# Single value groups, query and key projection units in two halves, router logits in three parts

## Chip, cores and metric

One core of one Trainium2 chip runs one program. The metric is the device time of that program in microseconds (us), lower is better. The engines are named as in the profile: PE (TensorE matmuls), PEld (its weight loads), DVE (VectorE), ACT (ScalarE), POOL (GpSimd) and SP (SyncE, here a queue of DMA issues).

## The reference

A pre-norm transformer layer over x of 8 batches, 1024 tokens and 256 features, all in float32:

```python
x = x + attn(layernorm(x))      # 16 heads of 16 features, causal mask, softmax
x = x + ffn(layernorm(x))       # router over 8 experts, 2 chosen for each token
# ffn: logits = rmsnorm(x) * router_scale @ router_w ; top 2 of softmax, renormalised
#      out = sum over the 2 experts of combine * (gelu(x @ g0.T) * (x @ g1.T)) @ linear
```

Attention is `softmax(q k^T / 4) v`; the feed-forward part has 512 hidden units in each expert.

## The kernel before

The program has two blocks. The first does attention, both norms and the routing for all eight batches; the second (L1411 on) runs the experts over 136 lists of rows and isn't touched.

In the first block the 16 heads of a batch are taken two at a time, so that a batch has eight **slots** s = 0 to 7, and a slot has twelve **steps** u = 0 to 11. One step of PE is, in this order:

- a **score piece** for the next slot (`max_scores`, L1233, with a mask product L1236 on the diagonal): raw scores of two heads, up to 512 columns each. DVE takes the row maxima from it (`reduce_piece`, L814).
- an **exponent piece** for this slot (`shifted_scores`, L1246): scores with the maximum already subtracted. ACT writes its exponential into one of four `probs` buffers (L652), and POOL zeroes the masked half of each diagonal tile (L558). Key tiles 0 to 3 have two such pieces each (steps 0 to 7), key tiles 4 to 7 one each (steps 8 to 11).
- **value groups** as `VALUES_AT` says (`values`, L1284): exponentials of one key tile times the values, summed up in OB. These matmuls use the array in column tiles of 32 (128*32 in the trace), all others here in 128 columns. A group of key tile kt waits for ACT's exponentials and POOL's mask of that tile. The widest quarter of the array gets 512, 512, 384, 384, 256, 256, 128 and 128 columns for kt = 0 to 7 (`query_runs`).
- in some steps the turned output of the slot before (`turn_output`, L1292, u = 3), and work "beside": for the batch before the output projection (L1194, `add`, slots 1 to 4 at u = 2), the turned rows and router logits (slot 6); for the batch to come the turned x, the query and key projection (`project_split`, L1174, slots 2 and 4) and the value projection (L1185, slots 3 and 5).

Each of these pieces but the value groups takes the next of three PSUM buffers, the **ring**, in the order in which `slot_uses` lists them. PE may fill a buffer when the engine that reads it (ACT or DVE) has taken the use three places earlier. The engines run in the order of the code; nothing is scheduled while it runs. As score and exponent pieces alternate, an exponent piece at u waits for DVE's maxima of the score piece at u - 1, and a score piece waits for ACT's exponentials of two pieces back, unless another use stands between.

A projection unit fills a whole buffer (two halves of 512 columns, f = 0 and 1). ACT copies both halves to the high part (L635), DVE then subtracts to get the low part (L792), DVE's count frees the buffer, and SP stores the parts (L398), which later slots load as rows of Q and K. Where a sequence's uses aren't a multiple of three, the ring would shift from batch to batch; `assert len(full) % 3 == 0` forbids it.

The touched names are `VALUES_AT` (L205), `SPLIT_AT` (L210), `LOGITS_AT` (L246), `split_high`, `split_low`, `project_split`, `logits`, `router_logits` and `store_split`.

Of the kernel before, what the change touches and what calls it, by code (L numbers as in the profile page):

```python
# [13 lines left out]
P = 128  # L14
# [6 lines left out]
E = 8  # L21
# [36 lines left out]
def preln_attention_then_routed_ffn(  # L58
# [35 lines left out]
    with ExitStack() as ctx:  # L94
# [110 lines left out]
        VALUES_AT = {1: (6, 7), 5: (0, 1), 9: (2, 3), 11: (4, 5)}  # L205
# [4 lines left out]
        SPLIT_AT = {(2, 1): 0, (2, 4): 1, (4, 1): 2, (4, 4): 3}  # L210
# [35 lines left out]
        LOGITS_AT, RANK_AT = {(6, 6 + m): m for m in range(HALF)}, (7, 8)  # L246
# [49 lines left out]
        first = [(name, n) for name in ("xturn", "qk", "v") for n in range(HALF)]  # L296
# [12 lines left out]
        final += [("logits", m) for m in range(HALF)] + [("rank", 0)]  # L309
# [54 lines left out]
        with nc.Block() as block:  # L364

            @block.sync
            def _(sp):
# [24 lines left out]
                def store_split(b, n):  # L392

                    which, half = n % 2, n // 2
                    hold(s_low, b * 4 + n + 1)
# [13 lines left out]
                def slot(b, s, before, behind):  # L409
# [18 lines left out]
                    if behind:  # L428
                        for (at, u), n in SPLIT_AT.items():
                            if at == s:  # L430
                                store_split(b + 1, n)
# [45 lines left out]
                sp.wait_ge(s_dve, Use(B, None, None, "logits", HALF - 1).taken)  # L477
# [141 lines left out]
            def _(act):  # L619
# [78 lines left out]
                for n in range(4):  # L698
                    split_high(Use(0, None, None, "qk", n), 0, n)
# [14 lines left out]
            def _(dve):  # L714
# [72 lines left out]
                def split_low(use, b, n):  # L787

                    dve.wait_ge(s_high, DC * (b * 4 + n + 1))
                    for f in range(DC):  # L790
                        high, low = staged[n % 2]
                        last = dve.scalar_tensor_tensor(  # L792
                            out=low[:, f], in0=use.bank[:, f * 512:(f + 1) * 512],
                            scalar=qk_bias[:, n % 2 * DC + f:n % 2 * DC + f + 1], in1=high[:, f].bitcast(F32),
                            op0=ALU.add, op1=ALU.subtract)
                    last.then_inc(s_dve, 1)
                    dve.wait_ge(s_dve, use.taken)
                    dve.sem_inc(s_low, 1)
# [93 lines left out]
                def logits(use, m):  # L892
                    tiles = slice(2 * m, 2 * m + 2)
                    dve.wait_ge(s_filled, use.filled)
                    dve.tensor_tensor(R["logits"][:, :, tiles], use.bank[:, 0:2 * E].rearrange("p (t e) -> p e t", e=E),
                                      V1["w"][:, tiles].unsqueeze(1).to_broadcast([P, E, 2]), ALU.mult).then_inc(s_dve, 1)
                    if m == HALF - 1:
                        dve.wait_ge(s_dve, use.taken)
# [154 lines left out]
                for n in range(4):  # L1053
# [21 lines left out]
                for m in range(HALF):  # L1075
# [57 lines left out]
            def _(pe):  # L1133
# [33 lines left out]
                def project_split(use, n):  # L1167

                    free(use)
                    which, half = n % 2, n // 2  # L1170
                    for f in range(DC):
# [26 lines left out]
                def router_logits(use, m):  # L1198
                    pe.wait_ge(use.free_sem, use.free)
                    for r in range(2):  # L1200
                        t = 2 * m + r
                        for c in range(DC):
                            last = pe.matmul(use.bank[:, r * E:(r + 1) * E], turned_all[:, c, t * P:(t + 1) * P],
# [91 lines left out]
                def beside(b, s, u, before, behind):  # L1295
# [13 lines left out]
                    if behind and split_at(s, u) is not None:  # L1309
                        n = split_at(s, u)  # L1310
                        if n % 2 == 0:
                            pe.wait_ge(s_act, Use(b, flags, s - 1, "xturn", n + 1).taken)
# [8 lines left out]
                    if before and (s, u) in LOGITS_AT:  # L1321
                        m = LOGITS_AT[s, u]
                        pe.wait_ge(s_act, Use(b, flags, s, "hturn", m).taken)
# [39 lines left out]
                for n in range(4):  # L1363
                    pe.wait_ge(s_act, Use(0, None, None, "xturn", n // 2 * 2 + 1).taken)
# [26 lines left out]
                for m in range(HALF):  # L1391
                    pe.wait_ge(s_act, Use(B, None, None, "hturn", m).taken)
# [221 lines left out]
```

## Time and profile before

| | |
|---|---|
| median of 3 runs | 2584.56 us (2579.21 to 2591.58) |
| the profiled execution | 2587.13 us, span 2585.4 us |
| busy PE, DVE, ACT, POOL | 2272.5, 1352.0, 971.0, 662.0 us |
| mean granted clock of PE | 0.953 of full speed |
| eight batches of slots | from 77.1 us to about 1790 us |
| experts | from about 1853 us to the end |

Busy time of PE is modelled at its ends and an average over stages with different limits. In the attention block what counts is where PE stands still and which engine ends that wait. In the rows of the timeline a wait stands in brackets with its length and its releaser, and xN means that N like instructions were merged.

### The profile page before, as it was taken

How to read it: one execution, taken by the hardware profiler on the slowest of the kernel's cores; microseconds unless marked ns; L12 is line 12 of the kernel's file. 1: busy time of each engine (PE TensorE's matmuls, PEld its weight loads, DVE VectorE, ACT ScalarE, POOL GpSimd, SP SyncE). 2: the span in 40 equal slices, each digit the busy share in tenths (PEclk: the TensorE clock that was granted, in tenths of full speed). 3: DMA queues.
4: the chain of work that ended last, by engine and by line, in shares of the span. 5: the costliest groups of instructions: out<-in, count | busy, mean ns of one | idle time of the engine just before them, and what ended most of it. 6: DMA issues, size and time to landing. Idle time of an engine off the chain costs nothing. (4 is left out here: it accounts for less than half of the span.)

```text
span 2585.4 us, 43969 instructions
## 1 busy us (share of the span) xinstructions
PE 2272.5 (88%) x14272; PEld 1559.0 (60%) x14273; DVE 1352.0 (52%) x2766; ACT 971.0 (38%) x1483; POOL 662.0 (26%) x979
## 2 busy tenths in 40 slices
PE   5888888888888988888888888887399999999998
PEld 3555555555555555555555555555288888888877
DVE  4655656755665675665567566564523222322222
ACT  1344444444444444444444444344122222222222
POOL 3111211222132132122213213224322223222322
PEclk9799999999999989999999999897699999999999
DMA  5132223223223222322321332224233333333332
GB/s 179 42 93 68 55 74 104 58 94 98 59 71 111 86 63 91 99 70 68 115 71 53 103 113 97 56 67 159 83 49 49 48 50 48 50 49 49 49 48 37
DMA packets 122737, 195.74 MB, mean 76 GB/s; under 512 B 14400, under 2 KB 80576, under 8 KB 121824
## 3 DMA queue, kind: packets, MB, share of 16 engines
q1 hardware_dynamic: 94512, 158.92, 20.6%
q0 software_dynamic: 25776, 33.84, 7.8%
q8 instruction: 90, 1.47, 0.2%
q10 hardware_dynamic: 2304, 1.05, 0.1%
q14 instruction: 55, 0.45, 0.1%
HBM read 99.11 MB, written 94.64 MB: 75 GB/s over the span
## 5 line engine op out<-in xcount | busy, mean ns | idle before, releaser
L814 DVE TENSOR_REDUCE maxima<-ring 128x2 f32<-128x1024 f32 (+3 forms) x768 | 724.7, 955 | 325.9 <-PE ring L1236 204.7
L652 ACT ACTIVATE shared<-ring 128x1024 f32<-128x1024 f32 (+2 forms) x576 | 507.4, 881 | 561.5 <-PE ring L1246 508.3
L1233 PE MATMUL ring<-KT,QT 96*128 96x512 f32 (+3 forms) x1536 | 487.8, 401 | 86.1 <-DVE maxima L814 68.1
L1246 PE MATMUL ring<-QT,KT 100*128 100x512 f32 (+3 forms) x1536 | 470.2, 389 | 96.0 <-DVE maxima L814 90.0
L558 POOL TENSOR_SCALAR_AFFINE_SELECT shared<-shared 128x256 f32<-128x256 f32 x384 | 156.3, 407 | 981.2 <-ACT shared L652 980.4
L1233 PEld LDWEIGHTS ring<-KT,QT 96*128 96x128 f32 x1536 | 257.4, 197 | 221.4 <-DVE maxima L814 93.0
L1246 PEld LDWEIGHTS ring<-QT,KT 100*128 100x128 f32 x1536 | 249.0, 195 | 181.5 <-DVE maxima L814 152.8
L1436 POOL DMA_INDIRECT out<-rows x136 | 211.2, 1553 | 523.4 <-DVE rows L1504 498.1
L1284 PE MATMUL OB<-shared,arena 128*32 128x256 f32 (+2 forms) x3840 | 295.4, 411 | 0.2 <-POOL shared L558 0.2
L1497 DVE TENSOR_TENSOR work<-work,ring 128x512 f32<-128x512 f32 x136 | 93.5, 687 | 367.9 <-PE ring L1548 364.1
L1564 PE MATMUL ring<-shared,work 128*128 x1088 | 263.4, 385 | 2.7 <-issue 1.9
L1546 PE MATMUL ring<-high_w,x_high 128*128 x544 | 248.1, 456 | 2.2 <-DVE x_low L1490 2.2
L1464 ACT ACTIVATE work<-OB 128x512 f32<-128x512 f32 x136 | 81.3, 597 | 445.0 <-PE OB L1555 445.0
L1548 PE MATMUL ring<-high_w,x_low 128*128 x544 | 215.3, 396 | 0.0
L1547 PE MATMUL ring<-low_w,x_high 128*128 x544 | 215.2, 396 | 0.0
L1564 PEld LDWEIGHTS ring<-shared,work 128*128 128x128 f32 x1088 | 195.9, 190 | 30.1 <-issue 5.2
L1284 PEld LDWEIGHTS OB<-shared,arena 128*32 128x32 f32 x3840 | 116.6, 114 | 146.9 <-issue 86.7
L652 ACT ACTIVATE work<-ring 128x256 f32<-128x256 f32 (+1 forms) x192 | 114.6, 597 | 221.3 <-PE ring L1246 218.7
L1236 PE MATMUL ring<-later_key,identb 128*128 128x128 bf16 x1024 | 151.3, 231 | 0.0
L1504 DVE TENSOR_SCALAR rows<-ring,rows 128x256 f32<-128x256 f32 x136 | 65.8, 484 | 145.7 <-DMA out<-rows 100.2
L558 POOL TENSOR_SCALAR_AFFINE_SELECT work<-work 128x256 f32<-128x256 f32 x128 | 52.8, 412 | 344.4 <-ACT work L652 343.8
L539 POOL DMA_INDIRECT routed<-rows,slot_index x120 | 123.4, 1028 | 25.2 <-issue 24.6
(167 smaller groups left out, 2397.2 us busy)
## 6 DMA issues: line engine op xcount, KB each, us to landing
split_qk<-shared SPq DMA_DIRECT2D x96, 512.0 KB, 3.8
QT<-split_qk SPq DMA_DIRECT2D x64, 384.0 KB, 3.9
KT<-split_qk SPq DMA_DIRECT2D x128, 192.0 KB, 4.5
rows<-routed SPq DMA_DIRECT2D x136, 129.0 KB, 2.1
arena<-x SPq DMA_DIRECT2D x16, 512.0 KB, 4.7
shared<-x SPq DMA_DIRECT2D x8, 1024.0 KB, 7.0
out<-shared SPq DMA_DIRECT2D x8, 1024.0 KB, 6.4
shared<-gate_w SPq DMA_DIRECT2D x4, 1024.0 KB, 5.2
```

Of the source, the lines that this page charges most:

```text
L558: pool.affine_select(out=diagonal, in_=diagonal, compare_op=ALU.is_ge, fill=0.0, base=0, pattern=[[0, 2], [1, P]], channel_multiplier=-1). ...
L652: act.activation(probs[kt % 4][:, :, lo:hi], scores_pair(use.bank, hi - lo), ACT.Exp, scale=float(HD) ** -0.5).then_inc(s_act, 1)
L814: dve.tensor_reduce(maxima[:, :, qt, piece], scores, AX.X, ALU.max).then_inc(s_dve, 1)
L1233: last = pe.matmul(use.bank[:, j * 512:j * 512 + n], QT[par][0:ROWS, qt * P:(qt + 1) * P], KT[par][j][0:ROWS, lo:hi], start=True, stop=not ...
L1236: last = pe.matmul(use.bank[:, j * 512 + n - P:j * 512 + n], identb[:], later_key[:], start=False, stop=True)
L1246: last = pe.matmul(use.bank[:, j * 512:j * 512 + hi - lo], KT[par][j][0:SCORED, kt * P:(kt + 1) * P], QT[par][0:SCORED, lo:hi], start=True ...
L1284: last = pe.matmul(OB[par][q:q + 32, first * P:end * P], V[par][:, kt, j], tiles, start=(kt == 0), stop=(kt == (7, 6)[half]))
L1436: pool.indirect_dma_start(out_rows[:, :], bass.IndirectOffsetOnAxis(ap=xe[:, r, D:D + 1].bitcast(I32), axis=0), ye[:, r, 0:D], None, bound ...
L1546: pe.matmul(summed, x_high[:, c, r % 2], high, start=(c == 0), stop=False)
L1547: pe.matmul(summed, x_high[:, c, r % 2], low, start=False, stop=False)
L1548: last = pe.matmul(summed, x_low[:, c, r % 2], high, start=False, stop=(c == DC - 1))
L1564: last = pe.matmul(down_banks[r % 2][:, 0:D], actT[:, r % 2, c * P:(c + 1) * P], w, start=(c == 0), stop=(c == HC - 1))
```

## The change

Three tables change, and the functions that follow them. The value groups, four pairs of two key tiles, become eight single ones, each placed two steps or more behind its exponent piece. A projection unit becomes two half units, each with a ring buffer of its own (only the first 512 columns of it) and its own count on ACT and DVE; they stand at u = 1, 2, 4, 5 of slots 2 and 4. The router logits of a batch are made in three parts of 2, 4 and 2 tiles, where four parts of 2 stood. A full batch then has 240 ring uses for 237, both multiples of three. No matmul, copy or DMA is added or taken away but for the logits' one DVE instruction.

```diff
-        VALUES_AT = {1: (6, 7), 5: (0, 1), 9: (2, 3), 11: (4, 5)}
+        VALUES_AT = {0: (6,), 1: (7,), 3: (0,), 5: (1,), 7: (2,), 9: (3,), 10: (4,), 11: (5,)}
-        SPLIT_AT = {(2, 1): 0, (2, 4): 1, (4, 1): 2, (4, 4): 3}
+        SPLIT_AT = {(2, 1): 0, (2, 2): 1, (2, 4): 2, (2, 5): 3, (4, 1): 4, (4, 2): 5, (4, 4): 6, (4, 5): 7}
-        LOGITS_AT, RANK_AT = {(6, 6 + m): m for m in range(HALF)}, (7, 8)
+        LOGITS_AT, RANK_AT = {(6, 6): 0, (6, 8): 1, (6, 9): 2}, (7, 8)
+        LOGIT_TILES = ((0, 2), (2, 6), (6, 8))
...
-                def project_split(use, n):
+                def project_split(use, part):
 
                     free(use)
+                    n, f = part // DC, part % DC
                     which, half = n % 2, n // 2
-                    for f in range(DC):
-                        features = slice(which * D + f * P, which * D + (f + 1) * P)
-                        for c in range(DC):
-                            last = pe.matmul(use.bank[:, f * 512:(f + 1) * 512], wqkv[:, c, features],
-                                             xT_all[:, c, half * 512:(half + 1) * 512],
-                                             start=(c == 0), stop=(c == DC - 1))
+                    features = slice(which * D + f * P, which * D + (f + 1) * P)
+                    for c in range(DC):
+                        last = pe.matmul(use.bank[:, 0:512], wqkv[:, c, features],
+                                         xT_all[:, c, half * 512:(half + 1) * 512],
+                                         start=(c == 0), stop=(c == DC - 1))
                     last.then_inc(s_filled, 1)
...
-                def split_high(use, b, n):
+                def split_high(use, b, part):
 
-                    if not isinstance(b, int) or b or n >= 2:
+                    n, f = part // DC, part % DC
+                    if f == 0 and (not isinstance(b, int) or b or n >= 2):
                         act.wait_ge(s_split[n % 2], 48 * (2 * b + n // 2))
                     act.wait_ge(s_filled, use.filled)
-                    for f in range(DC):
-                        act.activation(staged[n % 2][0][:, f], use.bank[:, f * 512:(f + 1) * 512], ACT.Identity,
-                                       bias=qk_bias[:, n % 2 * DC + f:n % 2 * DC + f + 1]).then_inc(s_high, 1)
+                    act.activation(staged[n % 2][0][:, f], use.bank[:, 0:512], ACT.Identity,
+                                   bias=qk_bias[:, n % 2 * DC + f:n % 2 * DC + f + 1]).then_inc(s_high, 1)
```

`split_low` on DVE is cut in the same way, and `store_split` waits for both halves.

**PE at the end of a slot.** The first place is steps 10 and 11 of slot 2 on PE, and the first score piece of slot 3. The names are: KT and QT, the rows of K and Q; a row `ring<-KT,QT` is a score piece, `ring<-QT,KT` an exponent piece, `OB<-` a value group. Lines of the changed kernel are three higher. Before:

```order
L1246 MATMUL ring<-QT_63,KT_0_57 128x256 [waits ring_read_by_scalar]
L1246 MATMUL ring<-QT_63,KT_1_58 128x256
L1233 MATMUL ring<-KT_0_53,QT_61 128x512 [waits ring_read_by_scalar]
L1233 MATMUL ring<-KT_1_54,QT_61 128x512
L1246 MATMUL ring<-QT_63,KT_0_57 128x128 [waits ring_read_by_vector]
L1246 MATMUL ring<-QT_63,KT_1_58 128x128
L1284 MATMUL OB<-shared,arena 32x256 [waits probs_masked,ring_read_by_scalar]
L1284 MATMUL OB<-shared,arena 32x256 x3
L1284 MATMUL OB<-shared,arena 32x128 [waits probs_masked,ring_read_by_scalar]
L1284 MATMUL OB<-shared,arena 32x128
L1284 MATMUL OB<-shared,arena 32x256 x2
L1233 MATMUL ring<-KT_0_53,QT_61 128x512 [waits ring_read_by_scalar]
```

and now:

```order
L1249 MATMUL ring<-QT_63,KT_0_57 128x256 [waits ring_read_by_scalar]
L1249 MATMUL ring<-QT_63,KT_1_58 128x256
L1287 MATMUL OB<-shared,arena 32x256 [waits probs_masked,ring_read_by_scalar]
L1287 MATMUL OB<-shared,arena 32x256 x3
L1236 MATMUL ring<-KT_0_53,QT_61 128x512 [waits ring_read_by_scalar]
L1236 MATMUL ring<-KT_1_54,QT_61 128x512
L1249 MATMUL ring<-QT_63,KT_0_57 128x128 [waits ring_read_by_vector]
L1249 MATMUL ring<-QT_63,KT_1_58 128x128
L1287 MATMUL OB<-shared,arena 32x128 [waits probs_masked,ring_read_by_scalar]
L1287 MATMUL OB<-shared,arena 32x128
L1287 MATMUL OB<-shared,arena 32x256 x2
L1236 MATMUL ring<-KT_0_53,QT_61 128x512 [waits ring_read_by_scalar]
```

Before, both groups (key tiles 4 and 5) stand behind the exponent piece of 128 columns; now group 4 stands ahead of the last score piece, between the pieces of step 10 and those of step 11.

**PE at a projection unit.** The second place is steps 1 and 2 of slot 2 on PE. `ring<-shared` of 128x512 is the projection, that of 128x256 the output projection of the batch before. One row of each score piece is left out at its start. Before:

```order
L1174 MATMUL ring<-shared 128x512 [waits ring_read_by_scalar]
L1174 MATMUL ring<-shared 128x512 x3
L1233 MATMUL ring<-KT_0_59,QT_64 128x256 [waits ring_read_by_vector]
L1236 MATMUL ring<-later_key,identb 128x128 x2
L1246 MATMUL ring<-QT_63,KT_0_57 128x384 [waits ring_read_by_scalar]
L1246 MATMUL ring<-QT_63,KT_1_58 128x384
L1194 MATMUL ring<-shared 128x256 [waits ring_read_by_vector]
L1194 MATMUL ring<-shared 128x256 x3
L1233 MATMUL ring<-KT_0_59,QT_64 128x128 [waits ring_read_by_vector]
```

and now:

```order
L1177 MATMUL ring<-shared 128x512 [waits ring_read_by_scalar]
L1177 MATMUL ring<-shared 128x512
L1236 MATMUL ring<-KT_0_59,QT_64 128x256 [waits ring_read_by_vector]
L1239 MATMUL ring<-later_key,identb 128x128 x2
L1249 MATMUL ring<-QT_63,KT_0_57 128x384 [waits ring_read_by_scalar]
L1249 MATMUL ring<-QT_63,KT_1_58 128x384
L1177 MATMUL ring<-shared 128x512 [waits ring_read_by_vector]
L1177 MATMUL ring<-shared 128x512
L1197 MATMUL ring<-shared 128x256 [waits ring_read_by_vector]
L1197 MATMUL ring<-shared 128x256 x3
L1236 MATMUL ring<-KT_0_59,QT_64 128x128 [waits ring_read_by_scalar]
```

Before, four matmuls stood together and the output projection waited for DVE to take their buffer. Now two stand in step 1 and two in step 2, and it's the second half that stands three uses behind the first, and waits for DVE.

## Rows read from the trace of the kernel before

**Rows 1.** Busy time by stretch (stretch, its length, engines, clock, DMA): six middle batches, last batch, experts.

```profile
283.30:1590.20 1306.90, 1145.07 (x8055) 714.70 (x8054) 831.89 (x1746) 565.12 (x798) 298.75 (x584) 0.96 0.28 84
...
1590.20:1790.00 199.80, 171.83 (x1275) 107.59 (x1273) 112.54 (x243) 98.42 (x131) 64.57 (x115) 0.95 0.26 77
...
1853.10:2585.40 732.30, 719.54 (x3536) 590.22 (x3536) 209.70 (x408) 199.93 (x408) 211.21 (x136) 0.99 0.30 48
```

**Rows 2.** Waits of PE in those six batches, 283.3 to 1590.2 us.

```profile
PE ring L1246 <- DVE maxima L814: 74.6, 152, 1.3
PE ring L1233 <- DVE maxima L814: 44.7, 78, 1.3
PE ring L1194 <- DVE shared L792: 25.0, 12, 2.1
```

**Rows 3.** Timeline of one batch, end of slot 2 (steps 10, 11, then 0).

```profile
1014.73 0.41 POOL L558 TENSOR_SCALAR_AFFINE_SELECT shared<-shared 128x256 f32<-128x256 f32 x1
1014.94 0.40 PE L1246 MATMUL ring<-QT,KT 100*128 100x256 f32 x2
...
1015.14 2.36 DVE L814 TENSOR_REDUCE maxima<-ring 128x2 f32<-128x1024 f32 x2 [1.39 <-PE ring L1233]
1015.18 0.64 PE L1233 MATMUL ring<-KT,QT 96*128 96x512 f32 x2
...
1016.42 0.44 PE L1246 MATMUL ring<-QT,KT 100*128 100x128 f32 x2 [0.60 <-DVE maxima L814]
...
1016.78 1.07 PE L1284 MATMUL OB<-shared,arena 128*32 128x256 f32 x16
...
1017.78 0.73 PE L1233 MATMUL ring<-KT,QT 96*128 96x512 f32 x2
```

**Rows 4.** Timeline of the same slot, steps 1 to 3: the first projection unit.

```profile
987.36 0.73 PE L1246 MATMUL ring<-QT,KT 100*128 100x512 f32 x2 [0.32 <-DVE maxima L814]
...
988.02 0.42 PE L1284 MATMUL OB<-shared,arena 128*32 128x128 f32 x8
...
988.58 3.70 PE L1174 MATMUL ring<-shared 128*128 128x512 f32 x8
991.72 0.80 PE L1233 MATMUL ring<-KT,QT 96*128 96x256 f32 x2
...
992.38 1.26 ACT L635 ACTIVATE shared<-ring,qk_bias 128x512 fp32r<-128x512 f32 x2 [3.17 <-PE ring L1174]
992.46 0.60 PE L1246 MATMUL ring<-QT,KT 100*128 100x384 f32 x2
...
993.68 1.41 DVE L792 SCALAR_TENSOR_TENSOR shared<-ring,qk_bias,shared 128x512 fp32r<-128x512 f32 x2 [5.51 <-ACT shared L635]
...
995.14 3.55 PE L1194 MATMUL ring<-shared 128*128 128x256 f32 x8 [2.08 <-DVE shared L792]
...
998.92 0.71 PE L1246 MATMUL ring<-QT,KT 100*128 100x512 f32 x2
```

**Rows 5.** The same slot, steps 4 to 7: the second projection unit.

```profile
1001.68 3.60 PE L1174 MATMUL ring<-shared 128*128 128x512 f32 x8
...
1006.21 1.92 PE L1284 MATMUL OB<-shared,arena 128*32 128x512 f32 x20
...
1008.14 0.50 PE L1233 MATMUL ring<-KT,QT 96*128 96x256 f32 x2
...
1009.25 0.44 PE L1246 MATMUL ring<-QT,KT 100*128 100x128 f32 x2 [0.48 <-DVE maxima L814]
...
1009.85 0.73 PE L1246 MATMUL ring<-QT,KT 100*128 100x512 f32 x2
```

**Rows 6.** Three further waits of score pieces: step 3 of slot 2, step 8 of slots 7 and 0.

```profile
1000.69 0.73 PE L1233 MATMUL ring<-KT,QT 96*128 96x512 f32 x2 [0.51 <-DVE maxima L814]
...
1366.91 0.76 PE L1233 MATMUL ring<-KT,QT 96*128 96x512 f32 x2 [1.25 <-DVE maxima L814]
...
1391.02 0.95 PE L1233 MATMUL ring<-KT,QT 96*128 96x512 f32 x2 [0.98 <-DVE maxima L814]
```

More of the change, by code:

```diff
@@ L295, in preln_attention_then_routed_ffn @@
         SEQUENCES, COUNTS, ENDINGS = {}, {}, {}
-        first = [(name, n) for name in ("xturn", "qk", "v") for n in range(HALF)]
+        first = [(name, n) for name, many in (("xturn", HALF), ("qk", 2 * HALF), ("v", HALF)) for n in range(many)]
         first += [("max", c) for c in range(STEPS)] + [("next", c) for c in range(AHEAD)] + [("qm", 0)]
@@ L308, in preln_attention_then_routed_ffn @@
         final = [("o", 0)] + [(name, m) for name in ("aturn", "add", "hturn") for m in range(HALF)]
-        final += [("logits", m) for m in range(HALF)] + [("rank", 0)]
+        final += [("logits", m) for m in range(len(LOGIT_TILES))] + [("rank", 0)]
         FINAL, FINAL_COUNTS, _ = count_uses(
@@ L428, in slot @@
                     if behind:
-                        for (at, u), n in SPLIT_AT.items():
-                            if at == s:
-                                store_split(b + 1, n)
+                        for (at, u), part in SPLIT_AT.items():
+                            if at == s and part % DC == DC - 1:
+                                store_split(b + 1, part // DC)
                 def sequence(b, before, behind):
@@ L476, in _ @@
                 load_linear(2)
-                sp.wait_ge(s_dve, Use(B, None, None, "logits", HALF - 1).taken)
+                sp.wait_ge(s_dve, Use(B, None, None, "logits", len(LOGIT_TILES) - 1).taken)
                 load_gates(2, 1, 4, 8)
@@ L697, in _ @@
                     copy_to(xT_all, Use(0, None, None, "xturn", m), m)
-                for n in range(4):
+                for n in range(4 * DC):
                     split_high(Use(0, None, None, "qk", n), 0, n)
@@ L892, in logits @@
                 def logits(use, m):
-                    tiles = slice(2 * m, 2 * m + 2)
+                    first, end = LOGIT_TILES[m]
+                    tiles = slice(first, end)
                     dve.wait_ge(s_filled, use.filled)
-                    dve.tensor_tensor(R["logits"][:, :, tiles], use.bank[:, 0:2 * E].rearrange("p (t e) -> p e t", e=E),
-                                      V1["w"][:, tiles].unsqueeze(1).to_broadcast([P, E, 2]), ALU.mult).then_inc(s_dve, 1)
-                    if m == HALF - 1:
+                    dve.tensor_tensor(R["logits"][:, :, tiles],
+                                      use.bank[:, 0:(end - first) * E].rearrange("p (t e) -> p e t", e=E),
+                                      V1["w"][:, tiles].unsqueeze(1).to_broadcast([P, E, end - first]), ALU.mult)\
+                        .then_inc(s_dve, 1)
+                    if m == len(LOGIT_TILES) - 1:
                         dve.wait_ge(s_dve, use.taken)
@@ L1052, in _ @@
                     normalise_x(t, Use(0, None, None, "xturn", t // 2 - 1).filled if t >= 2 else None)
-                for n in range(4):
+                for n in range(4 * DC):
                     split_low(Use(0, None, None, "qk", n), 0, n)
@@ L1074, in _ @@
                     rms_step(i)
-                for m in range(HALF):
+                for m in range(len(LOGIT_TILES)):
                     logits(Use(B, None, None, "logits", m), m)
@@ L1199, in router_logits @@
                     pe.wait_ge(use.free_sem, use.free)
-                    for r in range(2):
-                        t = 2 * m + r
+                    first, end = LOGIT_TILES[m]
+                    for t in range(first, end):
                         for c in range(DC):
-                            last = pe.matmul(use.bank[:, r * E:(r + 1) * E], turned_all[:, c, t * P:(t + 1) * P],
+                            last = pe.matmul(use.bank[:, (t - first) * E:(t - first + 1) * E], turned_all[:, c, t * P:(t + 1) * P],
                                              router[:, c], start=(c == 0), stop=(c == DC - 1))
@@ L1362, in _ @@
                     turn_x(Use(0, None, None, "xturn", m), 0, m)
-                for n in range(4):
-                    pe.wait_ge(s_act, Use(0, None, None, "xturn", n // 2 * 2 + 1).taken)
+                for n in range(4 * DC):
+                    pe.wait_ge(s_act, Use(0, None, None, "xturn", n // HALF * 2 + 1).taken)
                     project_split(Use(0, None, None, "qk", n), n)
```

29 lines of the change are left out of this document (14 added, 15 removed).

## The prediction

> **What bounds the kernel now.** I read the busy time by stretch first [rows 1]. Six middle batches take 1306.9 us, 217.8 each; PE is busy for 1145.07 of them (88%), DVE for 831.89 (64%), ACT and POOL for less. The experts (732 us) are PE at full clock and aren't touched. So the change must find its time where PE stands still in the slots, 1306.9 - 1145.1 = 162 us in six batches or 27 in each, and in the time at half clock: the mean granted clock is 0.96, so about 8% of the 1306.9 us, 105 us, ran at 1.2 GHz.
>
> Who ends PE's waits stands in the list of waits [rows 2]: exponent pieces (L1246) wait for DVE's maxima 74.6 us in 152 waits, about 0.5 each, score pieces (L1233) for the same 44.7 us, and the output projection (L1194) 25.0 us in 12 waits, 2.08 each, two in a batch. Those are 144 of the 162. DVE isn't full; it's late for single pieces, since with three buffers PE gets only two uses ahead.
>
> The timeline shows the pattern. At the end of slot 2 [rows 3] PE starts a 512-column score piece at 1015.18, and its exponent piece at 1016.42 only, after a wait of 0.60 for DVE, which is still at work on the score piece before. Directly behind that wait two value groups stand, which need no ring buffer. In step 1 [rows 4] the exponent piece waits 0.32 with the groups behind it again. In step 2 of the same slot PE has filled a whole buffer with the projection, ACT takes 1.26 us and DVE 1.41 one after the other, and the output projection, three uses later, waits 2.08.
>
> **Single value groups: what one more group costs.** No matmul is added, but there are four more switches between matmuls of 128 and of 32 columns' width in a slot, 32 in a batch. Two groups of 128 columns (256 in all) take 0.56 from their start to the next piece (988.02 to 988.58) [rows 4], two of 256 (512 in all) take 1.00 (1016.78 to 1017.78) [rows 3]. That is 0.44 for 256 columns and 0.12 fixed; groups 0 and 1 with 1024 columns should then take 1.88 and take 1.93 (1006.21 to 1008.14) [rows 5]. Entering costs about 0.10: an exponent piece of 128 columns lasts 0.36 until a group starts, one of 256 columns 0.24 until a score piece starts [rows 3]. The score piece behind a group is slower, 0.73 for 0.64 [rows 3], so 0.09 more. One more group costs 0.31 us, if nothing covers it. The Trainium skill, "TensorEngine Tiling (Array Packing)", Key Properties, says that a change of the tiling mode drains TensorE; the rows agree. By that rule alone, with no wait covered, the 32 added groups would cost 10 us a batch.
>
> **What each moved group covers.** The price ahead is its columns (0.22, 0.44, 0.66, 0.88 for 128, 256, 384, 512) plus 0.31; the columns come off at the old place.
> - Group 6 to u = 0: +0.53, less the wait of 0.32 [rows 4], less 0.22 at u = 1. Nothing, in every slot.
> - Group 4 to u = 10: +0.75, less the wait of 0.60, less 0.44, and 0.09 for a piece that no longer starts after a wait [rows 3]: -0.38. In seven slots, with about -0.2 in slot 0: -2.9 a batch.
> - Group 0 to u = 3: +1.19, less 0.51 for the wait of the next score piece, where DVE is held up by the output projection [rows 6], less 0.88: -0.2 in the slots with such a wait (five), nothing in two, +0.3 in slot 5: -0.7.
> - Group 2 to u = 7: +0.97, less 0.66. In slots 7 and 0, where DVE has router or norm work beside, the waits of 1.25 and 0.98 at step 8 [rows 6] take all of 0.97: -0.66 each. In the other six small waits cover part of the 0.31; I take +0.1 each (bounds 0 and 0.31): together -0.7.
>
> Sum -4.3 us a batch. Bounds: +9.9 if nothing is covered, and about -8 if the waits that remain in slots 0, 1 and 7 shrink too. Each group keeps two steps between its exponent piece and itself. POOL's mask of tile 5 ends at 1015.14 in a slot in which POOL also issues scatters [rows 3]; group 5 will start about 1016.2 there (1016.78 + 0.44, less some 1.0 gained from u = 7 on), so a microsecond is left. ACT's waits for free `probs` buffers get no later, since each group comes at its old step or before.
>
> **Projection in halves.** Before, from the unit's start to the exponent piece of step 3: 988.58 to 998.92, 10.34 us [rows 4]. Of these 1.6 are half clock: the output projection's 8 matmuls of 256 columns take 3.55, though 8 of 512 columns took 3.70 just before. Now: half unit 1.57 (half of 991.72 - 988.58), score piece 0.74, exponent piece. The half's matmuls end 1.8 after its start; ACT takes 0.63, DVE 0.70, with 0.1 between: the buffer is free at 3.3, while PE is through with both pieces at 2.9. So the second half waits about 0.4, PE takes another 1.57 for it, and the output projection follows at once (its buffer was DVE's 512-column score piece, free by 4.0). 6.9 us for 8.7 at full clock: -1.8 in each of two slots, and -1.6 once for the clock, which the 2.08 brought down in one of the two: -5.2.
>
> The second unit [rows 5] has no such wait now: 1001.68 to the exponent piece at 1009.85 is 8.17, with one wait of 0.48. In halves, with group 0 gone from there, the second half starts at 4.0 and its matmuls end at 5.8; ACT and DVE free it at 7.3, and step 7's score piece, three uses on, is ready at 6.2. It waits 1.1, and the exponent piece starts at 8.05. Without the new wait it would be 8.17 - 0.88 = 7.3: +0.75 twice, +1.5. Projection in all: -3.7 a batch. The DMAs are the same 12 a batch, and what they write is loaded two slots later; a half unit's delay of 2 us is hidden by the next slot of 25.
>
> **The rest.** Router logits: same matmuls, one DVE instruction and one ring use fewer in slot 6: nothing that I count. Clock: 105 us at half speed cost PE at most 52, 8.7 a batch; 1.6 is counted. With the long waits (2.08, 1.25, 0.98) shorter, I take another 1.5.
>
> **Sum.** -4.3 - 3.7 - 1.5 = -9.5 a batch, -57 for six. Batch 0 has nearly the same waits: -8. The last has no projection and fewer of the waits: -4. In the start, the last half's ACT and DVE parts end 0.63 + 0.70 earlier: -1.3. Together -70. The profiled execution took 2587.1 us (span 2585.4 and 1.7 around it), 2.5 above the median of 2584.56; on the scale of the median the forecast is 2514 us, for itself 2490 to 2540.
>
> **Rivals.**
> - *The clock stays up.* The waits that bring PE down to 1.2 GHz vanish nearly all, and of the 7.1 us a batch left at half clock all but one come back: -15 a batch, 2478 us. For it: the 2.08 waits, each a candidate. Against: single waits of up to 1.3 us for DVE's maxima [rows 2], of which I cover a part only. So 0.15. The Trainium skill, "TensorE: Matmul & The Clock Gate", section on depth-cycling through PSUM, says that a PE which idles shortly between groups of matmuls falls back and forth between its two clocks; by that the shorter waits would go on costing.
> - *Covered waits come back.* A group ahead delays the next score piece, so DVE gets it later and the next exponent piece waits as long as before. Then the groups' sum is nothing or a little worse, projection gives -3.7 a batch: 2557 us. For it: DVE ends 119 of the waits' 144 us. Against: DVE is 36% idle, and at 1015.14 it had itself waited 1.39 for PE [rows 3]. 0.2.
> - *Nothing moves*: what halves give (-26) is paid by half of the switches' cost: within 0.5% of 2584. 0.1.
> - *Slower: the switches aren't covered.* 32 groups by 0.31 cost 9.9 a batch, 79 in all, less 26: 2637 us. It decides once the groups cover under some 6 us of waits a batch, where I count 14; a late mask on POOL in the four slots with scatters would do it. 0.07.
>
> The likeliest has 0.48. What a measurement tells from no change is about 0.5%, 13 us. Faster by more: 0.82; within: 0.10; slower: 0.08. The range reaches from the first rival to the second and a little beyond: 2468 to 2566.
>
> **What the profile after would show.** PE's waits by kind: the output projection's 25.0 us for DVE gone, a new wait of the second half (about 0.4) and of step 7's score piece (about 1.1) behind it; exponent pieces waiting under 35 us in six batches for 74.6; a middle batch 208 us long; the mean clock 0.97 or more; eight group starts in a slot, each entered 0.1 late and followed by a 0.73 us piece. I'm wrong if value groups (L1287 now) themselves wait for POOL or ACT, if waits for DVE stay above 110 us, or if a switch costs more than 0.31.

## The result and the profile after

The changed kernel takes 2519.86 us (median of 4 runs, 2518.45 to 2527.41); the kernel before takes 2584.88 (4 runs, 2579.21 to 2591.58). The ratio is 0.9732, 95% interval 0.97 to 0.9763: 65 us faster, where the forecast was 2514 us and 70. The profiled execution took 2519.93 us, of which the span is 2518.2.

Busy time by stretch of the changed kernel, the columns as in [rows 1]: six middle batches; the last batch and what follows it, up to the first matmul of the experts; the experts.

```profile
278.10:1529.40 1251.30, 1150.32 (x8056) 680.96 (x8055) 838.01 (x1741) 576.67 (x798) 299.00 (x584) 0.99 0.29 88
1529.40:1784.80 255.40, 183.99 (x1328) 112.33 (x1328) 157.24 (x346) 109.27 (x140) 98.67 (x143) 0.85 0.31 99
1784.80:2518.20 733.40, 720.93 (x3536) 590.60 (x3536) 209.88 (x408) 200.17 (x408) 211.22 (x136) 0.99 0.31 47
```

The last two stretches of the kernel before, between the same places of the code:

```profile
1590.20:1853.90 263.70, 183.64 (x1330) 119.21 (x1328) 156.19 (x348) 107.76 (x140) 98.61 (x143) 0.84 0.30 96
1853.90:2585.40 731.50, 719.49 (x3536) 590.16 (x3536) 209.70 (x408) 199.93 (x408) 211.21 (x136) 0.99 0.30 47
```

Against [rows 1] the six batches are 55.6 us shorter (208.55 each for 217.8). The start and batch 0 gave 5.2 us (278.1 for 283.3), the last batch with what follows it 8.3. The experts, whose code isn't touched, took 1.9 us longer. PE's idle time in six batches fell from 161.8 to 101.0 us. That alone is 61 us; busy PE rose by 5 although the clock went from 0.96 to 0.99. I take the rise for the 32 added switches a batch, which stand in busy rows; that isn't shown, as it wasn't counted apart.

Waits of PE in those six batches (engine, line, releaser: us in all, times, longest); line numbers are three higher than in [rows 2].

```profile
PE ring L1249 <- DVE maxima L814: 43.1, 89, 1.5
PE ring L1236 <- DVE maxima L814: 27.5, 49, 1.1
PE ring L1236 <- DVE shared L793: 11.6, 12, 1.0
PE ring L1177 <- DVE shared L793: 10.3, 12, 0.9
PE ring L1225 <- DVE maxima L814: 4.8, 6, 0.9
PE ring L1236 <- DVE shared L804: 1.1, 6, 0.2
```

Exponent pieces wait 43.1 us for 74.6, score pieces 27.5 for 44.7, the output projection not at all for 25.0. New are score pieces behind a half unit (L1236, 12 times 0.97), half units themselves (L1177, 12 times 0.86) and a small piece of turned shifts (L1225, 6 times 0.8). No value group (L1287) is in the list.

Timeline of slot 2 of the same batch, steps 0 to 3, which answers to [rows 4]: first half unit, score piece, ACT's and DVE's parts, exponent piece, second half, output projection.

```profile
951.63 1.98 PE L1177 MATMUL ring<-shared 128*128 128x512 f32 x4
...
953.05 0.80 PE L1236 MATMUL ring<-KT,QT 96*128 96x256 f32 x2
...
953.72 0.69 ACT L636 ACTIVATE shared<-ring,qk_bias 128x512 fp32r<-128x512 f32 x1 [1.23 <-PE ring L1177]
...
953.79 0.59 PE L1249 MATMUL ring<-QT,KT 100*128 100x384 f32 x2
...
954.44 0.75 DVE L793 SCALAR_TENSOR_TENSOR shared<-ring,qk_bias,shared 128x512 fp32r<-128x512 f32 x1 [2.60 <-ACT shared L636]
...
955.24 1.99 PE L1177 MATMUL ring<-shared 128*128 128x512 f32 x4 [0.86 <-DVE shared L793]
...
957.06 1.89 PE L1197 MATMUL ring<-shared 128*128 128x256 f32 x8
...
959.06 0.71 PE L1249 MATMUL ring<-QT,KT 100*128 100x512 f32 x2
```

The stretch that took 10.34 us in [rows 4] takes 7.43 (951.63 to 959.06). The 2.08 us wait is gone, and the output projection takes 1.89 us for 3.55: PE is at 2.4 GHz here. In its place stands a wait of 0.86.

The same slot, steps 6 to 9, and the end of the slot, which answer to [rows 5] and [rows 3].

```profile
969.67 0.44 PE L1236 MATMUL ring<-KT,QT 96*128 96x128 f32 x2 [0.96 <-DVE shared L793]
...
970.51 0.73 PE L1249 MATMUL ring<-QT,KT 100*128 100x512 f32 x2 [0.27 <-DVE maxima L814]
...
971.96 1.22 PE L1236 MATMUL ring<-KT,QT 96*128 96x512 f32 x2
...
978.49 0.75 PE L1287 MATMUL OB<-shared,arena 128*32 128x256 f32 x8
...
979.17 0.73 PE L1236 MATMUL ring<-KT,QT 96*128 96x512 f32 x2
...
979.75 0.34 PE L1249 MATMUL ring<-QT,KT 100*128 100x128 f32 x2
```

At 979.75 the exponent piece of 128 columns follows the score piece at once; in [rows 3] it waited 0.60. Group 4, ahead of that score piece, is what gives DVE the time. At 969.67 the score piece of step 7 waits 0.96 for DVE's half, and 2.3 us later a score piece of 512 columns takes 1.22 us for 0.73, so PE is at 1.2 GHz. In six batches of this trace PE runs at half clock for 34.1 us in 7 stretches, each of which begins 1.5 to 2.5 us behind one of the 12 waits of this kind; in the kernel before it was 95.6 us in 25 stretches.

### The profile page after: what moved, and what is told of

Its sections match the earlier page's. It is cut to its first block and busy times, and to the rows that moved or that the text cites. A ratio compares the mean times of both kernels' runs of the same rounds, so it can differ in the third digit from the quotient of the medians.

```text
span 2518.2 us, 43989 instructions
## 1 busy us (share of the span) xinstructions
PE 2284.8 (91%) x14272; PEld 1514.0 (60%) x14273; DVE 1361.1 (54%) x2758; ACT 986.0 (39%) x1483; POOL 662.4 (26%) x979
## 3 DMA queue, kind: packets, MB, share of 16 engines
q8 instruction: 90, 1.47, 0.3%
## 5 line engine op out<-in xcount | busy, mean ns | idle before, releaser
L1236 PE MATMUL ring<-KT,QT 96*128 96x512 f32 (+3 forms) x1536 | 507.6, 414 | 66.1 <-DVE maxima L814 43.3
L1236 PEld LDWEIGHTS ring<-KT,QT 96*128 96x128 f32 x1536 | 250.3, 196 | 226.7 <-issue 95.4
L1287 PE MATMUL OB<-shared,arena 128*32 128x256 f32 (+2 forms) x3840 | 307.4, 397 | 0.0
L1287 PEld LDWEIGHTS OB<-shared,arena 128*32 128x32 f32 x3840 | 98.2, 109 | 125.8 <-issue 89.6
L1177 PE MATMUL ring<-shared 128*128 128x512 f32 x256 | 127.2, 624 | 12.3 <-DVE shared L793 12.3
```

The costliest lines, as they stand in the source:

```text
L1236: last = pe.matmul(use.bank[:, j * 512:j * 512 + n], QT[par][0:ROWS, qt * P:(qt + 1) * P], KT[par][j][0:ROWS, lo:hi], start=True, stop=not ...
L1287: last = pe.matmul(OB[par][q:q + 32, first * P:end * P], V[par][:, kt, j], tiles, start=(kt == 0), stop=(kt == (7, 6)[half]))
```

## The experiments

Step times below are medians over six middle batches, from the timeline, of those steps that ran at full clock, each counted from the start of its exponent piece to the start of the next one; the time at half clock is counted apart, from the same traces. A trace is of one execution: those of group2_back, last_half_later and logits_bunched took 2546.95, 2532.67 and 2550.8 us, 10.5 to 14 us more than their medians, so their time at half clock is probably high for these kernels. Twelve kernels were run. All ratios are to the kernel before, on the same chip.

### The two halves of the change, alone

`values_only` is the kernel before with the new table of value groups; `halves_only` is the changed kernel with the old one.

```diff
# values_only, against the kernel before
-        VALUES_AT = {1: (6, 7), 5: (0, 1), 9: (2, 3), 11: (4, 5)}
+        VALUES_AT = {0: (6,), 1: (7,), 3: (0,), 5: (1,), 7: (2,), 9: (3,), 10: (4,), 11: (5,)}
# halves_only, against the changed kernel
-        VALUES_AT = {0: (6,), 1: (7,), 3: (0,), 5: (1,), 7: (2,), 9: (3,), 10: (4,), 11: (5,)}
+        VALUES_AT = {1: (6, 7), 5: (0, 1), 9: (2, 3), 11: (4, 5)}
```

> Only the eight single value groups; projection in whole buffers, four logit parts. The prediction's terms give -4.3 us a batch and some of the clock: about -38 us (0.985 of before), output projection's 2.08 us waits still there. Rival 'covered waits come back': 0.998 to 1.002. Rival 'the halves carry it all': 1.00, and the halves alone 0.973. Rival 'the clock carries it': the granted clock of six middle batches stays at 0.96 and the time at 0.995 or more.

> Only projection in halves and logits in three parts; value groups in pairs as before. The prediction's terms: -5.2 + 1.5 a batch, where the +1.5 came from group 0 having left; with the pairs in place the second unit should cost about +0.5, so -4.5 a batch and -32 us (0.988). If parts add up, the two parts' gains make 65 us. Rival 'halves carry it all': 0.973. If half-clock time in the middle batches (95.6 us before, 34.1 after) falls already here to under 50 us, the clock's share belongs to the halves.

Measured: values_only 2555.57 us, 0.9873 (0.9847 to 0.99), 33 us faster than before; halves_only 2588.2 us, 0.999 (0.9973 to 1.0007), about 3 us where 32 were expected, and not clear of nothing. Together they are 0.9732, about 69 us on this chip's base of 2590.61: the parts don't add up. Waits of PE in six batches of values_only:

```profile
PE ring L1246 <- DVE maxima L814: 47.1, 94, 1.1
PE ring L1233 <- DVE maxima L814: 27.0, 48, 1.0
PE ring L1194 <- DVE shared L792: 25.2, 12, 2.1
PE ring L1233 <- DVE shared L792: 10.5, 12, 0.9
```

and of halves_only:

```profile
PE ring L1249 <- DVE maxima L814: 71.6, 154, 1.3
PE ring L1236 <- DVE maxima L814: 43.0, 77, 1.2
PE ring L1236 <- DVE shared L793: 11.6, 12, 1.0
PE ring L1177 <- DVE shared L793: 10.2, 12, 0.9
```

The waits for the maxima are the value groups' work alone, and the 25 us of the output projection the halves'. The fourth row of values_only is one that the prediction didn't have: with group 0 gone from step 5, the whole second unit makes a score piece wait 0.87 too. So the halves' new wait behind the second unit costs only where group 0 still stands there. At full clock, the halves on top of the old table change steps 4 to 8 of slot 2 from 11.00 to 11.88 us (+0.88), on top of the new one from 12.22 to 12.25; steps 0 to 3 gain 1.24 and 1.22 in each of slots 2 and 4. Halves and three logit parts together are worth 0.4 us a batch alone and 2.5 with the groups. The logit parts were not tried alone; what slot 6, where nothing else differs, holds of this is 0.2 us a batch lost without the groups and 0.1 gained with them. At full clock the whole change is worth 4.5 us a batch; most of the rest of the 65 us is the clock. Six batches of each:

```profile
284.60:1561.30 1276.70, 1157.95 (x8056) 687.21 (x8055) 835.75 (x1747) 571.76 (x798) 299.46 (x584) 0.98 0.28 86
```

```profile
278.50:1586.50 1308.00, 1154.43 (x8056) 720.68 (x8055) 833.27 (x1740) 571.27 (x798) 299.36 (x584) 0.95 0.28 84
```

values_only (first) spends 8.5 us a batch at half clock, halves_only (second) 19.9, before 15.9, the changed kernel 5.7. What halves_only gained at full clock it gave back there.

### One moved group, one more switch

`group4_only` moves group 4 alone; `one_more_switch` moves nothing between steps: at u = 9 group 2 is called just ahead of the exponent piece and group 3 just behind it, so that only the number of switches grows, by one in a slot.

```diff
# group4_only, against the kernel before
-        VALUES_AT = {1: (6, 7), 5: (0, 1), 9: (2, 3), 11: (4, 5)}
+        VALUES_AT = {1: (6, 7), 5: (0, 1), 9: (2, 3), 10: (4,), 11: (5,)}
# one_more_switch, against the kernel before
+                            if u == 9:
+                                values(g, par, 2, Use(b, flags, s, "exp", pieces_done(2) - 1).taken)
...
+                                if kt == 2:
+                                    continue
```

> Only group 4 moved from step 11 to step 10, all else before. By the terms -0.38 in seven slots of each of eight batches, -23 us, 0.991; step 11's exponent piece (0.60 us of wait in each slot before) waits no longer. If covered waits come back elsewhere: 1.000, with waits of DVE's maxima still near 119 us in six batches.

> The kernel before with group 2 put ahead of step 9's exponent piece instead of behind it, group 3 stays behind it: same matmuls, one more change between 128 and 32 columns in each of 64 slots, and no wait of PE of more than some tenths there to cover it. If a switch costs 0.31 us: +20 us, 1.008. If it costs about 0.18 (what the traces of before and after leave over, once waits and clock are taken out): +11 us, 1.004. If nothing: 1.000.

Measured: group4_only 2566.45 us, 0.9895 (0.9872 to 0.9918), 24 us, of which its full-clock steps hold 2.4 a batch (0.40 to 0.43 at step 11 of slots 1 to 5, nothing there in slot 6). one_more_switch 2593.73 us, 1.0016 (0.9998 to 1.0035), below both prices of its expectation; by the time alone, no cost isn't ruled out. PE's waits in its six batches:

```profile
PE ring L1246 <- DVE maxima L814: 71.4, 152, 0.9
PE ring L1233 <- DVE maxima L814: 41.3, 76, 1.2
```

Against [rows 2] they are 6.6 us shorter in six batches, 1.1 a batch. Eight switches by 0.31 less 1.1 is 1.4; the steps at full clock show +1.1 a batch, with steps 8 and 9 giving 0.33 to 0.34 in slots 1, 3 and 6, 0.17 to 0.18 in slots 2 and 4, and steps 8 and 9 of slot 7 missing. So the steps bear the price of a switch out, if slightly above 0.31. The total hardly moves because this kernel had 1.7 us a batch less at half clock than before, worth nearly the rest.

### Group 2 back to step 9, last half unit at step 8

From the step times two edits should have improved on the changed kernel: group 2 back beside group 3 (it had cost 1.8 us a batch), and the last half unit away from step 7's score piece.

```diff
# group2_back, against the changed kernel
-        VALUES_AT = {0: (6,), 1: (7,), 3: (0,), 5: (1,), 7: (2,), 9: (3,), 10: (4,), 11: (5,)}
+        VALUES_AT = {0: (6,), 1: (7,), 3: (0,), 5: (1,), 9: (2, 3), 10: (4,), 11: (5,)}
# last_half_later, against the changed kernel
-        SPLIT_AT = {(2, 1): 0, (2, 2): 1, (2, 4): 2, (2, 5): 3, (4, 1): 4, (4, 2): 5, (4, 4): 6, (4, 5): 7}
+        SPLIT_AT = {(2, 1): 0, (2, 2): 1, (2, 4): 2, (2, 8): 3, (4, 1): 4, (4, 2): 5, (4, 4): 6, (4, 8): 7}
```

`both` has both edits; `halves_late_pairs` is last_half_later with the old table of value groups.

> The changed kernel with group 2 put back beside group 3 at step 9 (seven places, three added switches in a slot). Theory from the steps at full clock: group 2 at step 7 costs about 1.8 us a batch, since its switch is covered in slots 0 and 7 alone: -14 us, 0.968 of before, 0.994 of the changed kernel. Prediction's term (it gains 0.7 a batch): +6 us, 0.9755. If smoothness itself (each group single) keeps the clock up: half-clock time in six batches rises above the changed kernel's 34 us and the gain is gone.

> The changed kernel with the second unit's second half at step 8 of slots 2 and 4 instead of step 5. Theory: the wait of step 7's score piece (0.97, with 0.27 behind it) is what remains of the projection, and every half-clock stretch of the six batches follows it. It goes: -1.2 in each of two slots and up to 34 us of half clock, -15 to -30 us in all, 0.962 to 0.967 of before. Rival (the wait moves on to step 9 or 10, where DVE has 1024-column maxima): 0.973.

> Both of the two: group 2 back at step 9 and the last half at step 8. If they add up: 0.957 to 0.962 of before. If step 9 with two groups and the half unit one step ahead crowd one place, DVE goes idle there and the sum falls short by 5 us or more.

> Value groups in pairs as in the kernel before; projection in halves, the last half at step 8. Halves alone with the last at step 5 measured 0.999: -1.24 us in steps 0 to 3 of two slots and +0.88 in steps 4 to 8, and more half clock. Theory: the second unit ate what the first gave. Without its wait: -1.2 twice a batch and nothing or little against it, less half clock than 95 us in six batches: 0.985 to 0.990. Rival (halves gain only together with single value groups): 0.997 to 1.001.

Measured: group2_back 2536.43 us, 0.9797 (0.976 to 0.9835); last_half_later 2520.0, 0.9734 (0.9704 to 0.9763); both 2541.67, 0.9821 (0.9784 to 0.9858); halves_late_pairs 2573.57, 0.9936 (0.9909 to 0.9963). The first three are no better than the changed kernel (0.9732, 0.97 to 0.9763, on another chip), two of them worse by the medians. Their steps don't explain it, as all three are faster at full clock. There group2_back is about 1.5 us a batch faster than the changed kernel: 2.1 in the steps that can be compared, less 0.65 for step 9 of slot 6, which never ran at full clock there and costs that much in `both`. last_half_later gains 1.0 us a batch where 2.4 were expected. The wait of step 7's score piece is gone, but the score piece of step 10 now waits 1.01 for DVE's maxima, as the rival had it. In slot 2 of one batch:

```profile
349.86 0.73 PE L1236 MATMUL ring<-KT,QT 96*128 96x512 f32 x2 [1.01 <-DVE maxima L814]
```

`both` got a new cost besides, 1.47 and 0.9 us at step 11 of slots 2 and 4, and is 0.3 us a batch faster. halves_late_pairs lies between its theory (0.985 to 0.990) and its rival (0.997 to 1.001): the halves do gain without single value groups, 1.7 us a batch at full clock, once the last half is out of the way. Six batches of group2_back:

```profile
275.20:1563.40 1288.20, 1192.41 (x8056) 714.62 (x8053) 836.90 (x1741) 572.41 (x798) 299.18 (x584) 0.94 0.28 86
```

PE is idle for 95.8 us, 5 less than in the changed kernel, and busy for 42 us more with the same matmuls, at a clock of 0.94 for 0.99: 26.2 us a batch at half clock for 5.7. Of the 26.2 us, 18.2 lie in slots 6 and 7, where the changed kernel has none: the router logits are made in slot 6, steps 6 to 11. That stretch in the changed kernel (first fence, one batch; all six are 13.90 us at 1.00) and in the longest of group2_back's (the others take 15.7 to 18.2):

```profile
446.70:460.60 13.90, 13.49 (x116) 9.60 (x116) 8.12 (x17) 6.31 (x11) 4.58 (x10) 1.00 0.00 1
```

```profile
1515.00:1534.30 19.30, 18.93 (x117) 13.19 (x114) 7.75 (x16) 6.14 (x11) 4.61 (x10) 0.66 0.01 2
```

The timeline of group2_back shows where the clock falls (L1206 are the logits, matmuls of 8 columns, L1145 the turned rows):

```profile
1517.83 0.60 PE L1145 MATMUL ring<-ident,rows 128*128 128x128 f32 x4
...
1519.16 0.73 PE L1249 MATMUL ring<-QT,KT 100*128 100x512 f32 x2 [0.28 <-ACT work L653]
1519.74 2.18 PE L1206 MATMUL ring<-router,shared 128*128 128x8 f32 x16
1521.78 1.20 PE L1236 MATMUL ring<-KT,QT 96*128 96x512 f32 x2
```

and in the changed kernel the same place, with group 2 in it:

```profile
449.68 0.86 PE L1287 MATMUL OB<-shared,arena 128*32 128x256 f32 x16
450.46 0.66 PE L1145 MATMUL ring<-ident,rows 128*128 128x128 f32 x4
450.87 0.71 PE L1236 MATMUL ring<-KT,QT 96*128 96x512 f32 x2
...
451.90 1.92 PE L1206 MATMUL ring<-router,shared 128*128 128x8 f32 x16
453.68 0.71 PE L1236 MATMUL ring<-KT,QT 96*128 96x512 f32 x2
```

Ahead of the fall at 1521.78 stands no wait but one of 0.28 us, and a block of 16 small matmuls, 2.18 us long. The changed kernel has the same block, without the wait and with group 2 between the pieces in front of it, and keeps its clock. Group 2 at step 7 costs its switch in the other slots and helps here. A block of 16 isn't needed: with the logits in four parts of eight matmuls, the stretch falls in five of six batches of group4_only, where no group stands at step 7, and in none of values_only, where group 2 does (groups 6 and 0 differ too). One batch of each:

```profile
453.50:469.00 15.50, 15.00 (x116) 10.79 (x116) 8.25 (x18) 6.20 (x11) 4.58 (x10) 0.89 0.00 1
...
456.60:470.60 14.00, 13.56 (x116) 9.72 (x115) 8.25 (x18) 6.31 (x11) 4.59 (x10) 1.00 0.00 1
```

last_half_later doesn't touch slot 6, and still the same stretch falls in some of its batches and not in others:

```profile
445.10:462.00 16.90, 16.81 (x117) 11.85 (x116) 7.75 (x16) 6.29 (x11) 4.60 (x10) 0.75 0.01 2
871.60:885.50 13.90, 13.47 (x117) 9.59 (x114) 8.16 (x17) 6.26 (x11) 4.59 (x10) 1.00 0.00 1
```

### The logits spread or bunched

If the logits' small matmuls bring the clock down, their arrangement should decide. `logits_spread` makes the three parts 2, 3 and 3 tiles, at steps 6, 8 and 10; `logits_bunched` makes them 1, 1 and 6 tiles at the old steps. `group2_back_logits_spread` and `last_half_logits_spread` are the kernels above with the spread logits.

```diff
# logits_spread, against the changed kernel
-        LOGITS_AT, RANK_AT = {(6, 6): 0, (6, 8): 1, (6, 9): 2}, (7, 8)
-        LOGIT_TILES = ((0, 2), (2, 6), (6, 8))
+        LOGITS_AT, RANK_AT = {(6, 6): 0, (6, 8): 1, (6, 10): 2}, (7, 8)
+        LOGIT_TILES = ((0, 2), (2, 5), (5, 8))
# logits_bunched, against the changed kernel
-        LOGIT_TILES = ((0, 2), (2, 6), (6, 8))
+        LOGIT_TILES = ((0, 1), (1, 2), (2, 8))
```

> The changed kernel with router logits at steps 6, 8 and 10 of slot 6 in parts of 2, 3 and 3 tiles, where they were at 6, 8 and 9 in parts of 2, 4 and 2. The same matmuls, the same waits elsewhere. The changed kernel's slot 6 ran at full clock in all six middle batches, so theory expects nothing here: 0.970 to 0.975 of before. Rival (fewer logits in one step leave PE busier and save waits): 0.968.

> Group 2 back at step 9 and the logits spread over steps 6, 8 and 10. With group 2 back alone the steps at full clock were 2.1 us a batch shorter than the changed kernel's, and yet the time was 0.9797, since 26 us a batch ran at half clock, most of it from steps 8 and 9 of slot 6. Theory: the logits, 8 columns wide, with no value group beside them bring PE's clock down there; apart from each other they don't. Then half clock falls under 8 us a batch and the time is 0.962 to 0.970. Rival (the clock falls because of where group 2 stands, logits or not): 0.977 to 0.982.

> The last half at step 8 of slots 2 and 4 and the logits spread. With the last half moved alone the steps at full clock were 1.0 us a batch shorter, and 14.8 us a batch ran at half clock, nearly all behind step 9 of slot 6. Theory: 0.963 to 0.969, half clock under 3 us a batch. Rival: 0.973, as without the spread logits.

> The changed kernel with the logits in parts of 1, 1 and 6 tiles at steps 6, 8 and 9 of slot 6: same matmuls, six tiles in one step. Theory (logits standing together bring the clock down): the mean granted clock of the second half of slot 6, 1.00 in all six middle batches of the changed kernel, falls to 0.75 or so in most; 3 us a batch, 0.980 to 0.985 of before. Rival (the clock follows waits alone): no change of the clock there, 0.973 to 0.975.

Measured: logits_spread 2518.05 us, 0.9717 (0.9688 to 0.9745); group2_back_logits_spread 2526.83, 0.976 (0.9734 to 0.9785); last_half_logits_spread 2505.23 (2495.82 to 2513.43), 0.9676 (0.9648 to 0.9703); logits_bunched 2536.8, 0.979 (0.9756 to 0.9824). In the bunched kernel the fall is back, in a kernel with group 2 at step 7. Slot 6, steps 6 to 11 of one batch, then two rows of its timeline there:

```profile
447.20:464.10 16.90, 16.39 (x117) 11.45 (x114) 7.66 (x16) 6.23 (x11) 4.60 (x10) 0.79 0.01 2
```

```profile
454.69 3.25 PE L1206 MATMUL ring<-router,shared 128*128 128x8 f32 x24
...
457.82 1.20 PE L1236 MATMUL ring<-KT,QT 96*128 96x512 f32 x2
```

Four of its six batches fall in this way (0.79 to 0.84), two stay at 1.00. Its full-clock steps are 0.6 us a batch slower than the changed kernel's, and 22.2 us a batch are at half clock for 5.7; 15.3 of them lie in slots 6 and 7, where the changed kernel has none. Against logits_spread, on one chip, bunching costs 19 us (0.979 for 0.9717, their intervals apart). The steps at full clock hold 5 of them (0.6 a batch), and the mean granted clock of the six executions is 0.957 for 0.967, so the arrangement of the small matmuls alone brings the clock down more often. Spread alone changed nothing that can be measured against the changed kernel; in its trace 10.8 us a batch are at half clock for 5.7, 8.5 of them in slots 2 and 4, where the half units stand, and slot 6 still falls in one batch of six. With the last half at step 8, four batches of six keep the clock through slot 6, for two without the spread. The other two still fall, at steps 10 and 11 and not at step 9, with no wait above 0.1 us in the 7 us ahead. Of its 10.8 us a batch at half clock, 8.5 lie in slot 7. One batch that keeps the clock and one that doesn't:

```profile
438.00:451.80 13.80, 13.54 (x116) 9.75 (x115) 7.96 (x17) 6.31 (x11) 4.52 (x10) 1.00 0.00 1
...
1478.20:1493.00 14.80, 14.71 (x117) 10.36 (x116) 7.84 (x16) 6.31 (x11) 4.60 (x10) 0.90 0.01 2
```

With group 2 back the same stretch is 15.40 us in all six batches, better than 15.7 to 19.3 and short of 13.9:

```profile
441.90:457.30 15.40, 14.85 (x117) 10.43 (x114) 8.04 (x17) 6.12 (x11) 4.60 (x10) 0.89 0.01 2
```

Its expectation was missed: 11.9 us a batch at half clock where under 8 were expected (in the fastest of its six executions, 2514.79 us), and 0.976 where the theory had 0.962 to 0.970. That is nearer the rival (0.977 to 0.982), by which where group 2 stands decides, logits or not: spreading made the falls shorter, but didn't take away one. last_half_logits_spread is the fastest kernel of the study by its median. Its time came as expected (0.9676 for 0.963 to 0.969), its time at half clock didn't (10.8 us a batch for under 3), so what made it faster isn't shown beyond the 1.0 us a batch of the later half. It is some 14 us ahead of the changed kernel by the medians' ratios (0.9676 and 0.9732), though the two were timed on different chips and their intervals touch at 0.97.

## Why the prediction was right, and where its steps missed

The total and a middle batch came out near the forecast (2514 and 2519.86 us; 208.3 and 208.55), and so did the mechanism: single groups cover waits for DVE's maxima, and halves take away the output projection's wait. But the sum reached that total with terms that missed in both directions, so its closeness is in part luck.

- **Group 4**: forecast -2.9 us a batch, measured -2.4 alone. Near, with the 0.60 of [rows 3] gone; slot 6, which was to gain 0.38, gained nothing.
- **Group 6**: forecast nothing, measured -1.06 (steps 0 and 1). In slots 2 to 6 step 0 grew by 0.05 and step 1 shrank by 0.24, where the forecast had +0.21 (0.53 less 0.32) and -0.22: the switch at step 0 was dearer in the sum than on the chip. Which of its three parts was hidden, the runs don't tell.
- **Group 0**: forecast -0.7, measured -0.6 (steps 2 to 5 of values_only; in slots 2 and 4 the 0.86 that other slots save at step 5 is missing, as the whole unit's wait of 0.87 stands there).
- **Group 2**: forecast -0.7, measured +1.8 (steps 6 to 9 of slots 0 to 6; slot 7 hasn't enough steps at full clock to tell). This is the step that failed among the groups. It gave six slots 0.1 each for a switch that "small waits" cover in part; slots 1 to 6 show 0.3 each on the mean, and one_more_switch 0.33 in the uncovered slots. The bound of 0.31 was about the right value. Slot 0 was to gain 0.66 from its wait of 0.98 [rows 6], and gained nothing.
- **First unit in halves**: forecast -1.8 a slot, measured -1.22. The forecast put the second half's wait at 0.4; it's 0.86. From the unit's start the buffer is free at 3.6 us and not 3.3 (ACT starts 2.09 after it, not 1.8, and ACT and DVE take 0.69 and 0.75, not 0.63 and 0.70), and PE is there at 2.75, not 2.9.
- **Second unit**: forecast +0.75 a slot over before with group 0 gone. The wait at step 7 came as forecast (0.96 for 1.1), but the whole unit has one of 0.87 at its own third use on, once group 0 is gone, so the halves cost +0.03 on top of the groups. The error was to compare with the unit as it stood before the groups moved.
- **The clock**: forecast -3.1 us a batch (1.6 in the projection and 1.5 elsewhere). The full-clock steps hold 4.5 of the 9.3 us a batch, so the clock gave 4.8: half-clock time fell from 15.9 to 5.7 us in the two traces. Half of the gain is here, where the forecast had a third.
- **The rest**: the start and batch 0 gave 5.2 us for 9.3 forecast, the last batch with what follows it 8.3 for 4, and the experts cost 1.9 for nothing.

By the sum's own parts, at full clock it had -4.3 for groups and -2.1 for projection, and the runs show -2.0 and -2.5 (of which 0.1 is the logits'); its total was met since the clock gave 1.7 us more than forecast.

Of the signs that the prediction named, five came: the output projection's wait gone, step 7's wait, the batch's length, a mean clock of 0.97 or more (0.99 in the middle batches; 0.966 over the whole execution), no waits of value groups; and waits for DVE are 98 us in all, below the 110 that would have refuted it. Two didn't: exponent pieces wait 43.1 us and not under 35, and a switch costs 0.33 us where nothing covers it, a little over the 0.31 that was to be its most. The rivals: covered waits came back only in part (119 us of waits for maxima are 75); the switches' price is real and was paid once, at group 2; and the clock stayed up further than the forecast, short of the first rival. The Trainium skill, "TensorEngine Tiling (Array Packing)", Key Properties, has it that a change of tiling mode drains the engine; one_more_switch agrees, with 0.33 us for one excursion to 32 columns and back.

What stays open is what exactly decides whether the clock falls at one of the places where it may. In last_half_later one order of instructions gave slot 6 at 0.75 in one batch and at 1.00 in another. And why the last batch gave twice its forecast wasn't looked into.

## What to carry to other kernels

Work that needs no buffer is best placed one piece at a time where a wait already stands, and its switch (0.3 us here) counts in full wherever no wait stands: look slot by slot, not at one typical slot. Cost a part of a change against the kernel with the other parts in it; here one alone gave 33 us, the other 3, and both 69 on the same base. And an edit that saves time in each step may still lose if the engine's clock falls elsewhere, so read the granted clock by stretch and over several batches, next to the step times.

## What the runs showed of the hardware

PE's clock fell from 2.4 to 1.2 GHz without a long wait: behind 16 or 24 matmuls of 8 columns in a row (2.18 and 3.25 us), with no wait above 0.28 and 0.42 us in the rows ahead, and behind a wait of 0.96 us followed by one of 0.27. In group4_only it fell among blocks of eight (0.96 to 1.03 us each), with no wait above 0.1 in the rows ahead. With group 2 among the small matmuls the stretch took 13.9 us at 1.00 in all six batches of the changed kernel, without it 15.7 to 19.3 at 0.89 to 0.66. The Trainium skill, "TensorE: Matmul & The Clock Gate", section "A second HAM failure mode: psum-queue depth-cycling", tells of an engine that idles briefly between groups of matmuls and goes back and forth between its clocks. The falls behind the waits of 0.96 agree; those at the logits came while PE stood hardly still at all.
